# Moving DVE work of a two-layer graph network kernel to ACT and POOL and widening what stays

## The chip, the cores and the metric

The kernel runs on one core of a Trainium2 chip. The metric is the device time of one execution in microseconds (us). Engines are PE (matrix), DVE (vector), ACT (scalar), POOL (GpSimd) and SP (which here issues all DMAs).

## The reference, cut to what matters

There are 128 graphs of 128 nodes with 512 features and a 128x128 boolean adjacency each. Two layers follow each other; both see all of a graph.

```python
h = maximum(layernorm(x), 0)
m = h @ map_w.T + map_b                          # layer 0
n = m per head / norm(m per head)                # 8 heads of 64
cos_adj = (n @ n.T with masked entries 0) > 0.1
q, k = m @ q_w.T + q_b, m @ k_w.T + k_b
p = softmax(where(mask, NEG, q @ k.T / 8)) * keep
adj = cos_adj * p
out = relu((adj @ sem) @ gcn_W.T / (adj.sum(-1) + 1))
x = x + out
h = maximum(layernorm(x), 0)                     # layer 1: 4 heads of 64
x = x + softmax(where(adj, q1 @ k1.T / 8, -max)) @ v1 @ Wo + bo
```

Here `adj` of layer 0 serves as the mask itself (true is blocked), and `keep` is 0 for a node whose column 0 is blocked. Layer 1 uses the same matrix the other way round.

## The kernel before, in words

**Precision.** Every matmul of layer 0 and 1 is done in fp16 with operands split into an upper and a lower part (hi, lo): hi is an fp16 copy, lo is the fp32 value minus hi. Each product is three matmuls (hi hi, hi lo, lo hi). ACT makes the upper parts (functions named `..._upper`), DVE or POOL the lower parts (`..._lower`), and DMA transposes turn them.

**The pipeline.** The work is written out by hand as slots, one for each graph, and five engine programs walk the same slots. In slot t the engines work on layer 0 attention of graph t, on the projections of graphs t+1 to t+3 and on layer 1 of graphs t-1 to t-5. Projections are made for two graphs at a time, so even and odd slots differ: an even slot holds m, v and the layer 1 values, an odd slot holds q, k, the norms and directions, and the layer 1 queries and keys. Eight slots are one iteration of a hardware loop (14 iterations), and the rest is straight code. An even and the odd slot behind it are called a pair here.

**Banks.** Projections go through two PSUM banks in turn, in the order of `PROJ_UNITS` (L63): even slots m01, m23, wo, va, lv, vb, odd slots q01, q23, k01, lq, k23, wo, lk. With 13 units in a pair, a unit begins on PE only when the unit two places before it has been read out of its bank (semaphores `proj_out`). So k23 waits for the eviction of k01, wo for lq, lk for k23, lv for wo, vb for va. Who evicts: `features` on DVE (L946) for m, q and k, `v_features`, `lqk_lower`, `lv_lower` and `result` on DVE for the others.

**Order in an odd slot.** PE (L1441): scores, cosines, q01, q23, weighted sums of the graph before, l1 sums, norms, k01, lq, the two transposes of the inverse norms (`spread_inv_norm`, L1383), k23, wo, lk. DVE (L1103): `scores_mask`, `o1_rows(5)`, the q evictions, `gate`, `o1_rows(4)`, `norm_sums`, `attended`, `k_features(0)`, `residual`, `k_lower(0)`, `lqk_lower` of lq, `directions` 0 and 1, `directions_lower(0)`, `k_features(1)`, `directions_lower(1)`, `k_lower(1)`, `result`, `lqk_lower` of lk. ACT (L848): `x_rows`, `scores_exp`, `o1_upper(5)`, q upper parts, `e_upper`, `o1_upper(4)`, k upper part 0, lq upper part, `directions_upper` 0 and 1, `h1_rows`, k upper part 1, `h1_upper`, lk upper part. POOL (L689): `h1_lower`, `squares_last`, `keep_and_block`, `x_lower`, `o1_lower(5)`, `q_lower(0)`, `inverse_norms`, `q_lower(1)`, `e_lower`, `norm_l1`, `o1_lower(4)`.

**Order in an even slot.** DVE: `scores_mask`, `l1_mask(4)`, `l1_max(4)`, `m_features(0)`, `l1_mask(3)`, `gate`, `l1_max(3)`, `m_features(1)`, `attended`, `result`, `residual`, eviction of va, `x_stats`, `lv_lower`, `square_rest`, eviction of vb. ACT: `scores_exp`, `l1_exp(4)`, `e_upper`, `l1_exp(3)`, v, lv, `h1_rows`, `h1_upper`, v. POOL: `h1_lower`, `v_lower`, `keep_and_block`, `p1_lower(4)`, `e_lower`, `p1_lower(3)`, `squares`, `norm_l1`, `norm_l0`. SP follows with the transposes and loads of L520 to L540.

`norm_l1` (four small POOL instructions) needs the statistics at the end of `residual`; `h1_rows` on ACT needs `norm_l1`. In `attended` and `residual`, layer 0's output is scaled from PSUM into `x1` and the residual is then added in SBUF.

Of the kernel before, what the change touches and what calls it, by code (L numbers as in the profile page):

```python
# [39 lines left out]
P = 128  # L40
# [122 lines left out]
def build(nc, x, adj, map_w, map_b, q_w, q_b, k_w, k_b, gcn_map_w, gcn_map_b, gcn_W, Wq, Wk, Wv, Wo, bo, out):  # L163
# [13 lines left out]
    with ExitStack() as ctx:  # L177
# [27 lines left out]
        v_unscale = sb("v_unscale", [P, 2])  # L205
        y_scale = sb("y_scale", [P, 1])
# [78 lines left out]
        gain = sb("gain", [P, H])  # L285
        lmx = sb("lmx", [P, H1])
# [91 lines left out]
        gain_done = sem("gain_done")  # L378
# [169 lines left out]
        def _(pool):  # L548
# [72 lines left out]
            def keep_and_block(s):  # L621
                if s.has(1):
                    r = (s.n + 1) % 4
                    pool.wait_ge(a_in[r], s.at(lambda t: 16 * ((t + 1) // 4 + 1)))
                    wait(pool, x1_done, s.at(lambda t: t - 2))
                    settle(pool, settled_pool, s.i)
                    nc.gpsimd.tensor_scalar(keep[:, r:r + 1], adj_in[:, r, 0:1], -1.0, 1.0, ALU.mult,
                                            ALU.add).then_inc(kept, 1)
# [8 lines left out]
            def squares(s):  # L637
                if s.has(2):
                    u = s.proj("m23")
                    pool.wait_ge(proj_out[u.bank], u.before + 1)  # L640
                    if s.has(0):
                        pool.wait_ge(mix_full, s.mix("norm", back=1).full)
                    nc.gpsimd.tensor_tensor(sq_t[:, :, :], m_sb[:, :, :], m_sb[:, :, :], ALU.mult).then_inc(squared, 1)
# [18 lines left out]

# [26 lines left out]
            def slot(s):  # L689
                if s.odd:  # L690
# [8 lines left out]
                    e_lower(s)  # L699
                    norm_l1(s)  # L700
                    o1_lower(s, 4)
                else:
# [6 lines left out]
                    squares(s)  # L709
# [24 lines left out]
        def _(act):  # L734
# [10 lines left out]
            def scores_exp(s):  # L745
                if s.has(0):
                    wait(act, den_done, s.at(lambda t: t - 1))
                    for a in range(2):
                        half = slice(4 * a, 4 * a + 4)
                        act.wait_ge(neg_mx_done, s.at(lambda t: 2 * t + a + 1))  # L750
                        exp_rows(e_sb[:, half, :], neg_mx[:, half], 4, e_done, row_sum[:, s.n % 2, half])

            def l1_exp(s, behind):
                if s.has(-behind):
                    b = (s.n - behind) % 2
                    act.wait_ge(neg_lmx_done, s.at(lambda t: t - behind + 1))
# [72 lines left out]

            def directions_upper(s, g):  # L830
# [17 lines left out]
            def slot(s):  # L848
                if s.odd:
# [6 lines left out]
                    o1_upper(s, 4)  # L856
                    qk_upper(s, "k", k_sb, k_hl, 0, k_hi)
# [3 lines left out]
                    h1_rows(s)  # L861
                    qk_upper(s, "k", k_sb, k_hl, 1, k_hi)
                    h1_upper(s)
                    lqk_upper(s, "lk", lk_hl, LK)
                else:
# [3 lines left out]
                    l1_exp(s, 3)  # L869
                    v_upper(s, "va", 2)  # L870
# [23 lines left out]
        def _(dve):  # L894
            def max_rows(src, mxs, neg, mx_sem, neg_sem, count):

                nc.vector.tensor_reduce(mxs, src, AX_X, ALU.max).then_inc(mx_sem, 1)  # L897
                dve.wait_ge(mx_sem, count)
                nc.vector.tensor_scalar(neg, mxs, -SCALE, LOG_EXP_SCALE, ALU.mult, ALU.add).then_inc(neg_sem, 1)  # L899

            def scores_mask(s):
                if s.has(0):
# [3 lines left out]
                    for a in range(2):  # L906
                        half = slice(4 * a, 4 * a + 4)
                        nc.vector.scalar_tensor_tensor(  # L908
                            out=e_sb[:, half, :], in0=adj_in[:, s.n % 4, :].unsqueeze(1).broadcast_to([P, 4, P]),
                            scalar=-BLOCKED, in1=s_ps[:, a], op0=ALU.mult, op1=ALU.add).then_inc(masked, 1)  # L910
                        dve.wait_ge(masked, s.at(lambda t: 2 * t + a + 1))
                        max_rows(e_sb[:, half, :], mx[:, half], neg_mx[:, half], mx_done, neg_mx_done,
                                 s.at(lambda t: 2 * t + a + 1))

            def gate(s):
                if s.has(0):
                    dve.wait_ge(e_done, s.at(lambda t: 2 * t + 2))
# [19 lines left out]
            def l1_max(s, behind):  # L937
                if s.has(-behind):
# [3 lines left out]
                    wait(dve, p1_done, s.at(lambda t: t - behind - 1))  # L942
                    max_rows(p1_sb[:, b], lmx[:, :], neg_lmx[:, b, :], lmx_done, neg_lmx_done,
                             s.at(lambda t: t - behind + 1))
# [104 lines left out]
            def directions_lower(s, g):  # L1049

                if s.has(1):
                    cols = slice(g * P, (g + 1) * P)
                    dve.wait_ge(dir_hi, s.at(lambda t: t + 1 + g + 1))
                    nc.vector.tensor_tensor(dir_hl[:, 1, :, cols], m_sb[:, :, cols], dir_hl[:, 0, :, cols],
                                            ALU.subtract).then_inc(dir_lo, 1)

            def attended(s):

                if s.has(-1):
# [10 lines left out]
                    nc.vector.tensor_scalar(gain[:, :], inv_den[:, :], keep[:, (s.n - 1) % 4:(s.n - 1) % 4 + 1],  # L1070
                                            v_unscale[:, 0:1], ALU.mult, ALU.mult).then_inc(gain_done, 1)
                    dve.wait_ge(gain_done, s.at(lambda t: t))
                    for a in range(2):
                        ins = nc.vector.scalar_tensor_tensor(
                            out=x1[:, r, :].rearrange("p (c a d) -> p a c d", a=2, d=DK)[:, a],
                            in0=av(a)[:, :, 0:DK], scalar=0.0,
                            in1=gain[:, 4 * a:4 * a + 4].unsqueeze(2).broadcast_to([P, 4, DK]),
                            op0=ALU.max, op1=ALU.mult)
                    ins.then_inc(av_scaled, 1)

            def residual(s):
                if s.has(-1):
                    b, r = (s.n - 1) % 2, (s.n - 1) % 8
                    dve.wait_ge(av_scaled, s.at(lambda t: t))
                    dve.wait_ge(xres_in[b], s.at(lambda t: 16 * ((t - 1) // 2 + 1)))
                    nc.vector.tensor_tensor(x1[:, r, :], x1[:, r, :], xres[:, b, :], ALU.add).then_inc(x1_done, 1)  # L1086
# [16 lines left out]
            def slot(s):  # L1103
                scores_mask(s)
                if s.odd:
# [7 lines left out]
                    k_features(s, 0)  # L1113
                    residual(s)
# [10 lines left out]
                else:  # L1125
# [9 lines left out]
                    residual(s)  # L1135
# [33 lines left out]
            def other_scales():  # L1169
# [73 lines left out]
        def _(pe):  # L1243
# [245 lines left out]
```

## Time and profile before

| what | value |
|---|---|
| median of three runs (lowest, highest) | 3025.55 us (3017.62, 3028.49) |
| the profiled execution: time, span on the core | 3011.81 us, 3010.0 us |
| granted TensorE clock, mean | 0.976 |
| busy share PE, DVE, ACT, POOL | 88%, 82%, 53%, 65% |
| DMA engines, mean busy share | about 50% |

Busy times of PE are of overlapping matmuls and their ends are modelled, so pauses of PE are read best between the starts of its instructions. The idle time in brackets of a timeline row is what stood ahead of that instruction, with its releaser.

### The profile page before, as it was taken

The page shows a single profiled execution, that of the slowest core. Times are in us where ns is not written, and L with a number is a line of the kernel's source. Part 1 is how long each engine was busy: PE and PEld are TensorE (multiplying, and loading weights), DVE is VectorE, ACT ScalarE, POOL GpSimd, SP SyncE. Part 2 cuts the span into 40 slices and gives each one's busy share as a digit, 9 for nine tenths or more (in the row PEclk, how much of TensorE's full clock was granted, in tenths as well). Part 3 has the DMA queues.
Part 4 walks back from the last instruction along what each step waited for, and adds up shares of the span by engine and source line. Part 5 has one row for each costly group of instructions (what it writes and reads, how often), then busy time and mean ns, then how long its engine had stood idle before and what let it go on. Part 6 is the DMA issues. An engine that isn't in the chain of part 4 may idle for free. (4 is left out here: it accounts for less than half of the span.)

```text
span 3010.0 us, 86409 instructions
## 1 busy us (share of the span) xinstructions
PE 2659.2 (88%) x30682; PEld 2082.4 (69%) x30809; DVE 2480.6 (82%) x4224; ACT 1584.2 (53%) x4181; POOL 1970.7 (65%) x2268
## 2 busy tenths in 40 slices
PE   6789898998899898998989989898998988989995
PEld 3667776776776776776777777676776766767773
DVE  4488898888888788898888889788888888889884
ACT  1355555555555555555555555455555555555553
POOL 0576776766666676676776677676676766676662
PEclk8899999999999999999999999999999999999997
DMA  3245555555555554554555455454555555455543
GB/s 95 47 90 111 100 113 96 104 103 98 105 103 97 105 105 96 104 109 94 107 105 99 100 106 106 93 106 96 102 108 93 109 102 96 100 109 102 110 85 82
DMA packets 829205, 300.05 MB, mean 100 GB/s; under 512 B 772560, under 2 KB 778192, under 8 KB 828752
## 3 DMA queue, kind: packets, MB, share of 16 engines
q1 hardware_dynamic: 828752, 294.04, 50.4%
q8 instruction: 281, 4.60, 0.7%
q14 instruction: 172, 1.41, 0.2%
HBM read 75.80 MB, written 33.55 MB: 36 GB/s over the span
## 5 line engine op out<-in xcount | busy, mean ns | idle before, releaser
L741 ACT ACTIVATE e_ec<-e_ec,neg_mx 128x128 f32<-128x128 f32 x1024 | 396.5, 388 | 219.8 <-DVE neg_mx L899 210.0
L1318 PE MATMUL proj_ps<-w_v_hi,h_t 128*128 128x512 f16 x1024 | 326.1, 380 | 77.8 <-DVE v_rows_sb L979 74.6
L1310 PE MATMUL proj_ps<-h_t,w_m_hi 128*128 128x256 f16 x2048 | 351.6, 279 | 9.5 <-DMA h_t<-h_hl 9.5
L1310 PE MATMUL proj_ps<-h_t,w_k_hi 128*128 128x256 f16 x2048 | 346.2, 274 | 0.0
L1310 PE MATMUL proj_ps<-h_t,w_q_hi 128*128 128x256 f16 x2048 | 339.5, 273 | 0.0
L773 ACT ACTIVATE v_sb<-v_rows_sb 128x512 f16<-128x512 f32 x128 | 80.6, 630 | 470.9 <-DVE v_rows_sb L979 470.9
L597 POOL TENSOR_TENSOR e_ec<-e_ec 128x1024 f16<-128x1024 f32 x128 | 283.5, 2215 | 54.7 <-ACT e_ec L766 54.7
L1310 PE MATMUL proj_ps<-h_t,w_m_lo 128*128 128x256 f16 x1024 | 284.2, 278 | 0.0
L1310 PE MATMUL proj_ps<-h_t,w_k_lo 128*128 128x256 f16 x1024 | 280.9, 274 | 0.0
L1310 PE MATMUL proj_ps<-h_t,w_q_lo 128*128 128x256 f16 x1024 | 279.1, 273 | 0.0
L592 POOL TENSOR_TENSOR p_hl<-p_sb,p_hl 128x512 f16<-128x512 f32 x128 | 148.4, 1159 | 179.8 <-ACT p_hl L760 179.8
L1318 PEld LDWEIGHTS proj_ps<-w_v_hi,h_t 128*128 128x128 f16 x1024 | 99.9, 98 | 225.5 <-DVE v_rows_sb L979 91.5
L972 DVE TENSOR_TENSOR qk_hl<-qk_sb,qk_hl 128x512 f16<-128x512 f32 x128 | 143.4, 1120 | 131.8 <-ACT qk_hl L828 128.1
L580 POOL TENSOR_TENSOR h_hl<-h_sb,h_hl 128x512 f16<-128x512 f32 x128 | 148.9, 1163 | 137.1 <-ACT h_hl L801 137.1
L1310 PEld LDWEIGHTS proj_ps<-h_t,w_m_hi 128*128 128x128 f16 x2048 | 199.1, 100 | 42.9 <-issue 12.2
L908 DVE SCALAR_TENSOR_TENSOR e_ec<-adj_in,s_ps 128x512 f32<-128x512 uint8 x256 | 174.1, 680 | 59.7 <-issue 55.1
L1318 PE MATMUL proj_ps<-w_o_hi,o_t 128*128 128x512 f16 x512 | 175.0, 383 | 52.6 <-DVE lq_hl L997 45.1
L1310 PEld LDWEIGHTS proj_ps<-h_t,w_q_hi 128*128 128x128 f16 x2048 | 195.2, 98 | 28.5
L1310 PEld LDWEIGHTS proj_ps<-h_t,w_k_hi 128*128 128x128 f16 x2048 | 196.9, 98 | 22.7
L1310 PE MATMUL proj_ps<-h_t,w_lk_hi 128*128 128x256 f16 x1024 | 171.3, 273 | 40.1 <-DVE qk_sb L950 37.5
L1318 PE MATMUL proj_ps<-w_lv_hi,h_t 128*128 128x256 f16 x1024 | 178.8, 273 | 24.7 <-DVE ybuf L1099 24.7
L634 POOL TENSOR_SCALAR block<-adj_in 128x128 bf16<-128x128 uint8 x128 | 38.3, 299 | 246.4 <-DVE p_sb L931 241.2
(205 smaller groups left out, 8096.0 us busy)
## 6 DMA issues: line engine op xcount, KB each, us to landing
xa<-in_x_dram SPq DMA_DIRECT2D x128, 256.0 KB, 3.0
xres<-in_x_dram SPq DMA_DIRECT2D x128, 256.0 KB, 2.8
out_dram<-ybuf SPq DMA_DIRECT2D x128, 256.0 KB, 2.2
h_t<-h_hl SPq DMA_TRANSPOSE x256, 3.2
ec_t<-e_ec SPq DMA_TRANSPOSE x256, 3.2
adj_in<-in_adj_dram SPq DMA_DIRECT2D x128, 16.0 KB, 2.1
p_t<-p_hl SPq DMA_TRANSPOSE x128, 3.4
o_t<-o_hl SPq DMA_TRANSPOSE x128, 3.6
```

The lines of the kernel that those rows point to most:

```text
L580: nc.gpsimd.tensor_tensor(h1_hl[:, a, 1, :], h1_sb[:, a, :], h1_hl[:, a, 0, :], ALU.subtract).then_inc(h1_lo, 1)
L592: nc.gpsimd.tensor_tensor(p1_hl[:, b, 1], p1_sb[:, b], p1_hl[:, b, 0], ALU.subtract).then_inc(p1_lo, 1)
L597: nc.gpsimd.tensor_tensor(e_hl[:, 1], e_sb[:, :, :], e_hl[:, 0], ALU.subtract).then_inc(e_lo, 1)
L634: nc.gpsimd.tensor_scalar(block1[:, s.n % 4, :], adj_in[:, s.n % 4, :], -1.0, BLOCKED, ALU.add, ALU.mult).then_inc(blocked1, 1)
L741: ins = nc.scalar.activation(e[:, h, :], e[:, h, :], ACT.Exp, bias=neg[:, h:h + 1], scale=SCALE, accum_out=sums[:, h:h + 1])
L773: nc.scalar.activation(v_sb[:, 0, (s.n + ahead) % 4, :, 0:DK], v_rows_sb[:, s.n % 2 + ahead - 2, :].rearrange("p (h d) -> p h d", h=H), AC ...
L908: nc.vector.scalar_tensor_tensor(out=e_sb[:, half, :], in0=adj_in[:, s.n % 4, :].unsqueeze(1).broadcast_to([P, 4, P]), scalar=-BLOCKED, in ...
L972: nc.vector.tensor_tensor(k_hl[:, 1, c, :], k_sb[:, c, :], k_hl[:, 0, c, :], ALU.subtract).then_inc(k_lo, 1)
L1310: ins = nc.tensor.matmul(out, w[a][:, i, c * P:(c + 1) * P], h[:, :, b, i, :], start=n == 0, stop=n == len(passes) - 1)
L1318: ins = nc.tensor.matmul(ps, h[:, a, i, :], w[b][:, i, :], start=first and n == 0, stop=n == len(passes) - 1)
```

## The change

- Layer 0 mask and row maximum are made once over 128x1024 instead of twice over 128x512.
- The negated maxima (`neg_mx`, `neg_lmx`), which are the biases of the exponentials, are made by ACT (`Copy` with scale and bias) instead of DVE; `lmx` gets two buffers.
- `k_features` moves from DVE to ACT, as two 128x256 `Identity` activations for each half. On ACT, part 0 stands behind `o1_upper(4)`, part 1 behind `h1_rows`.
- `squares` moves from POOL to ACT (even slot, behind `l1_exp(3)`).
- `directions_lower` moves from DVE to POOL, between `e_lower` and `norm_l1`; `m_features` now waits for it.
- `attended` drops the `gain` instruction; it scales PSUM in place with `keep` (which now carries the unscale factor) and `inv_den`, then adds the residual straight from PSUM into `x1`; `residual` keeps only the statistics (`x1_stats`).

```diff
@@ POOL
+            def directions_lower(s, g):
+                if s.has(1):
+                    cols = slice(g * P, (g + 1) * P)
+                    pool.wait_ge(dir_hi, s.at(lambda t: t + 1 + g + 1))
+                    nc.gpsimd.tensor_tensor(dir_hl[:, 1, :, cols], m_sb[:, :, cols], dir_hl[:, 0, :, cols],
+                                            ALU.subtract).then_inc(dir_lo, 1)
@@ POOL slot, odd
                     e_lower(s)
+                    directions_lower(s, 0)
+                    directions_lower(s, 1)
                     norm_l1(s)
@@ POOL slot, even
-                    squares(s)
@@ ACT
-                    for a in range(2):
-                        half = slice(4 * a, 4 * a + 4)
-                        act.wait_ge(neg_mx_done, s.at(lambda t: 2 * t + a + 1))
-                        exp_rows(e_sb[:, half, :], neg_mx[:, half], 4, e_done, row_sum[:, s.n % 2, half])
+                    act.wait_ge(mx_done, s.at(lambda t: t + 1))
+                    nc.scalar.activation(neg_mx[:, :], mx[:, :], ACT.Copy, bias=LOG_EXP_SCALE, scale=-SCALE).then_inc(neg_mx_done, 1)
+                    act.wait_ge(neg_mx_done, s.at(lambda t: t + 1))
+                    exp_rows(e_sb[:, :, :], neg_mx[:, :], H, e_done, row_sum[:, s.n % 2, :])
...
+            def k_features(s, half):
+                if s.has(1):
+                    u = s.proj(f"k{2 * half}{2 * half + 1}")
+                    act.wait_ge(proj_full, u.full)
+                    wait(act, k_lo, s.at(lambda t: t + half))
+                    for c in (2 * half, 2 * half + 1):
+                        ins = nc.scalar.activation(k_sb[:, c, :], proj_ps[:, u.bank, c % 2 * 2 * P:(c % 2 + 1) * 2 * P],
+                                                   ACT.Identity, bias=bias_k[:, c:c + 1], scale=unscale[:, K:K + 1])
+                    ins.then_inc(proj_out[u.bank], 1)
+            def squares(s):
...
+                    nc.scalar.activation(sq_t[:, :, :], m_sb[:, :, :], ACT.Square).then_inc(squared, 1)
@@ ACT slot, odd
                     o1_upper(s, 4)
+                    k_features(s, 0)
                     qk_upper(s, "k", k_sb, k_hl, 0, k_hi)
                     lqk_upper(s, "lq", lq_hl, LQ)
                     directions_upper(s, 0)
                     directions_upper(s, 1)
                     h1_rows(s)
+                    k_features(s, 1)
                     qk_upper(s, "k", k_sb, k_hl, 1, k_hi)
@@ DVE, scores_mask
+                    nc.vector.scalar_tensor_tensor(
+                        out=e_sb[:, :, :], in0=adj_in[:, s.n % 4, :].unsqueeze(1).broadcast_to([P, H, P]),
+                        scalar=-BLOCKED, in1=s_ps[:, :, :, :].rearrange("p a b n -> p (a b) n"), op0=ALU.mult,
+                        op1=ALU.add).then_inc(masked, 1)
+                    dve.wait_ge(masked, s.at(lambda t: t + 1))
+                    nc.vector.tensor_reduce(mx[:, :], e_sb[:, :, :], AX_X, ALU.max).then_inc(mx_done, 1)
@@ DVE, m_features
+                    wait(dve, dir_lo, s.at(lambda t: t + 2))
@@ DVE, attended
-                    nc.vector.tensor_scalar(gain[:, :], inv_den[:, :], keep[:, (s.n - 1) % 4:(s.n - 1) % 4 + 1],
-                                            v_unscale[:, 0:1], ALU.mult, ALU.mult).then_inc(gain_done, 1)
...
+                        nc.vector.scalar_tensor_tensor(
+                            out=av(a)[:, :, 0:DK], in0=av(a)[:, :, 0:DK], scalar=keep[:, (s.n - 1) % 4:(s.n - 1) % 4 + 1],
+                            in1=inv_den[:, 4 * a:4 * a + 4].unsqueeze(2).broadcast_to([P, 4, DK]),
+                            op0=ALU.mult, op1=ALU.mult).then_inc(av_scaled, 1)
...
+                        ins = nc.vector.scalar_tensor_tensor(
+                            out=x1[:, r, :].rearrange("p (c a d) -> p a c d", a=2, d=DK)[:, a], in0=av(a)[:, :, 0:DK], scalar=0.0,
+                            in1=xres[:, b, :].rearrange("p (c a d) -> p a c d", a=2, d=DK)[:, a], op0=ALU.max, op1=ALU.add)
-                    nc.vector.tensor_tensor(x1[:, r, :], x1[:, r, :], xres[:, b, :], ALU.add).then_inc(x1_done, 1)
@@ DVE slot, odd
                     attended(s)
-                    k_features(s, 0)
-                    residual(s)
+                    x1_stats(s)
                     k_lower(s, 0)
                     lqk_lower(s, "lq", lq_hl, LQ, 0)
                     directions(s, 0)
                     directions(s, 1)
-                    directions_lower(s, 0)
-                    k_features(s, 1)
-                    directions_lower(s, 1)
                     k_lower(s, 1)
@@ PE, scores
-                    wait(pe, av_scaled, s.at(lambda t: t - 1))
+                    wait(pe, x1_done, s.at(lambda t: t - 1))
```

## Rows read from the trace of the kernel before

**Rows 1.** The page, busy time of each engine with its share of the span.

```profile
PE 2659.2 (88%) x30682; PEld 2082.4 (69%) x30809; DVE 2480.6 (82%) x4224; ACT 1584.2 (53%) x4181; POOL 1970.7 (65%) x2268
```

**Rows 2.** Timeline of PE, 1582 to 1670 us (start us, busy us, instruction, idle before).

```profile
1582.78 0.84 PE L1328 MATMUL s_ps<-qk_hl 64*128 64x128 f16 x24
...
1596.36 0.28 PE L1318 MATMUL proj_ps<-w_lv_hi,h_t 128*128 128x256 f16 x1 [0.54 <-DVE ybuf L1099]
...
1598.88 0.27 PE L1318 MATMUL proj_ps<-w_lv_hi,h_t 128*128 128x256 f16 x1
1600.66 0.39 PE L1318 MATMUL proj_ps<-w_v_hi,h_t 128*128 128x512 f16 x1 [1.51 <-DVE v_rows_sb L979]
...
1603.72 0.84 PE L1328 MATMUL s_ps<-qk_hl 64*128 64x128 f16 x24
...
1622.44 0.38 PE L1318 MATMUL proj_ps<-w_o_hi,o_t 128*128 128x512 f16 x1 [1.37 <-DVE lq_hl L997]
...
1624.78 0.39 PE L1310 MATMUL proj_ps<-h_t,w_lk_hi 128*128 128x256 f16 x2 [0.88 <-DVE qk_sb L950]
...
1627.50 0.84 PE L1328 MATMUL s_ps<-qk_hl 64*128 64x128 f16 x24
...
1669.86 0.84 PE L1328 MATMUL s_ps<-qk_hl 64*128 64x128 f16 x24
```

**Rows 3.** Groups of DVE instructions by shape (busy us, mean ns, idle before).

```profile
L1086 DVE TENSOR_TENSOR x<-x,xres 128x512 f32<-128x512 f32 x128 | 175.9, 1374 | 0.1
...
L908 DVE SCALAR_TENSOR_TENSOR e_ec<-adj_in,s_ps 128x512 f32<-128x512 uint8 x256 | 174.1, 680 | 59.7 <-issue 55.1 <-PE s_ps L1328 2.0
L919 DVE SCALAR_TENSOR_TENSOR e_ec<-c_ps,e_ec 128x1024 f32<-128x1024 f32 x128 | 155.4, 1214 | 5.6 <-ACT e_ec L741 5.6
...
L899 DVE TENSOR_SCALAR neg_mx<-mx 128x4 f32<-128x4 f32 x256 | 133.9, 523 | 8.9
L1070 DVE TENSOR_SCALAR gain<-inv_den,keep,v_unscale 128x8 f32<-128x8 f32 x128 | 113.0, 883 | 4.7
L1074 DVE SCALAR_TENSOR_TENSOR x<-s_ps,gain 128x256 f32<-128x256 f32 x256 | 96.7, 419 | 4.4
```

**Rows 4.** Timeline of DVE in the odd slot that starts at 1603.72 us.

```profile
1619.57 1.84 DVE L972 TENSOR_TENSOR qk_hl<-qk_sb,qk_hl 128x512 f16<-128x512 f32 x1 [2.14 <-ACT qk_hl L828]
...
1622.00 1.27 DVE L1045 TENSOR_TENSOR m_sb<-m_sb,mix_ps 128x512 f32<-128x512 f32 x2
```

**Rows 5.** Timeline of ACT in the same odd slot.

```profile
1618.60 0.42 ACT L820 ACTIVATE o_hl<-o_sb 128x256 f16<-128x256 f32 x1 [4.86 <-DMA o_t<-o_hl]
```

**Rows 6.** Timeline of POOL: `norm_l1` of an even slot, first and last, then `e_lower`.

```profile
1599.71 0.19 POOL L669 TENSOR_SCALAR ve<-mv 128x1 f32<-128x1 f32 x1 [1.92 <-DVE mv L1092]
...
1600.96 0.19 POOL L674 TENSOR_TENSOR shift<-nm,rstd 128x1 f32<-128x1 f32 x1
...
1618.74 2.13 POOL L597 TENSOR_TENSOR e_ec<-e_ec 128x1024 f16<-128x1024 f32 x1
```

**Rows 7.** Groups of ACT and POOL instructions by shape, columns as in Rows 3.

```profile
L828 ACT ACTIVATE qk_hl<-qk_sb 128x512 f16<-128x512 f32 x256 | 152.0, 617 | 15.3 <-DVE qk_sb L950 11.2
L766 ACT ACTIVATE e_ec<-e_ec 128x1024 f16<-128x1024 f32 x128 | 135.3, 1057 | 59.1 <-DVE e_ec L919 56.9
L793 ACT ACTIVATE h_sb<-x,shift,rstd 128x512 f32<-128x512 f32 x128 | 102.9, 804 | 57.2 <-POOL shift L674 57.2
...
L886 ACT ACT_TABLE_LOAD x1 | 1.3, 1283 | 5.1 <-PE proj_ps L1264 5.1
...
L618 POOL TENSOR_TENSOR qk_hl<-qk_sb,qk_hl 128x512 f16<-128x512 f32 x128 | 149.6, 1169 | 2.2 <-ACT qk_hl L828 2.2
```

**Rows 8.** Stretches of 2 us: length, PE busy (instructions), granted clock, DMA share, GB/s.

```profile
152.00:154.00 2.00, 0.14 (x2) 1.00 0.77 262
...
156.00:158.00 2.00, 1.64 (x9) 0.60 0.03 8
158.00:160.00 2.00, 2.00 (x12) 0.54 0.00 0
```

More of the change, by code:

```diff
@@ L284, in build @@
         inv_den = sb("inv_den", [P, H])
-        gain = sb("gain", [P, H])
-        lmx = sb("lmx", [P, H1])
+        lmx = sb("lmx", [P, 2, H1])
         neg_lmx = sb("neg_lmx", [P, 2, H1])
@@ L626, in keep_and_block @@
                     settle(pool, settled_pool, s.i)
[L627 removed]
+                    nc.gpsimd.tensor_scalar(keep[:, r:r + 1], adj_in[:, r, 0:1], v_unkept[:, :], v_unscale[:, 0:1], ALU.mult,
                                             ALU.add).then_inc(kept, 1)
@@ L635, in keep_and_block @@
                                             ALU.mult).then_inc(blocked1, 1)
[L637 to L643, printed above, removed]
             def squares_last(s):
@@ L755, in l1_exp @@
                     b = (s.n - behind) % 2
+                    act.wait_ge(lmx_done, s.at(lambda t: t - behind + 1))
+                    nc.scalar.activation(neg_lmx[:, b, :], lmx[:, b, :], ACT.Copy, bias=LOG_EXP_SCALE, scale=-SCALE).then_inc(neg_lmx_done, 1)
                     act.wait_ge(neg_lmx_done, s.at(lambda t: t - behind + 1))
@@ L828, in qk_upper @@
                     nc.scalar.activation(dst[:, 0, c, :], src[:, c, :], ACT.Copy).then_inc(done, 1)
+            def k_features(s, half):
[8 more added lines that the diff above has]
+            def squares(s):
+                if s.has(2):
+                    u = s.proj("m23")
+                    act.wait_ge(proj_out[u.bank], u.before + 1)
+                    if s.has(0):
+                        act.wait_ge(mix_full, s.mix("norm", back=1).full)
+                    nc.scalar.activation(sq_t[:, :, :], m_sb[:, :, :], ACT.Square).then_inc(squared, 1)
             def directions_upper(s, g):
@@ L894, in _ @@
         def _(dve):
[L895 to L899, printed above, removed]
             def scores_mask(s):
@@ L905, in scores_mask @@
                     wait(dve, e_lo, s.at(lambda t: t))
[L906 to L913, printed above, removed]
+                    nc.vector.scalar_tensor_tensor(
[4 more added lines that the diff above has]
+                    nc.vector.tensor_reduce(mx[:, :], e_sb[:, :, :], AX_X, ALU.max).then_inc(mx_done, 1)
             def gate(s):
                 if s.has(0):
-                    dve.wait_ge(e_done, s.at(lambda t: 2 * t + 2))
+                    dve.wait_ge(e_done, s.at(lambda t: t + 1))
                     dve.wait_ge(c_full, s.at(lambda t: t + 1))
@@ L941, in l1_max @@
                     dve.wait_ge(mix_out[u.bank], u.before + 1)
-                    wait(dve, p1_done, s.at(lambda t: t - behind - 1))
-                    max_rows(p1_sb[:, b], lmx[:, :], neg_lmx[:, b, :], lmx_done, neg_lmx_done,
-                             s.at(lambda t: t - behind + 1))
+                    wait(dve, neg_lmx_done, s.at(lambda t: t - behind - 1))
+                    nc.vector.tensor_reduce(lmx[:, b, :], p1_sb[:, b], AX_X, ALU.max).then_inc(lmx_done, 1)
             def features(s, name, dst, c0, factor, bias):
@@ L1069, in attended, with x1_stats @@
                     dve.wait_ge(kept, s.at(lambda t: t))
[L1070 to L1072 removed]
                     for a in range(2):
[L1074 to L1081 removed]
+                        nc.vector.scalar_tensor_tensor(
+                            out=av(a)[:, :, 0:DK], in0=av(a)[:, :, 0:DK], scalar=keep[:, (s.n - 1) % 4:(s.n - 1) % 4 + 1],
+                            in1=inv_den[:, 4 * a:4 * a + 4].unsqueeze(2).broadcast_to([P, 4, DK]),
+                            op0=ALU.mult, op1=ALU.mult).then_inc(av_scaled, 1)
+                    dve.wait_ge(xres_in[b], s.at(lambda t: 16 * ((t - 1) // 2 + 1)))
+                    for a in range(2):
+                        dve.wait_ge(av_scaled, s.at(lambda t: 2 * (t - 1) + a + 1))
+                        ins = nc.vector.scalar_tensor_tensor(
+                            out=x1[:, r, :].rearrange("p (c a d) -> p a c d", a=2, d=DK)[:, a], in0=av(a)[:, :, 0:DK], scalar=0.0,
+                            in1=xres[:, b, :].rearrange("p (c a d) -> p a c d", a=2, d=DK)[:, a], op0=ALU.max, op1=ALU.add)
+                    ins.then_inc(x1_done, 1)
+            def x1_stats(s):
                 if s.has(-1):
[L1083 to L1086 removed]
+                    r = (s.n - 1) % 8
                     dve.wait_ge(x1_done, s.at(lambda t: t))
@@ L1134, in slot @@
                     result(s)
-                    residual(s)
+                    x1_stats(s)
                     v_features(s, "va", 0)
@@ L1365, in weighted_sums @@
                     pe.wait_ge(v_lo, s.at(lambda t: t))
-                    wait(pe, masked, s.at(lambda t: 2 * t + 2) if s.has(0) else 0)
+                    wait(pe, masked, s.at(lambda t: t + 1) if s.has(0) else 0)
                     for p in range(H):
```

18 lines of the change are left out of this document (6 added, 12 removed).

## The prediction

> **What bounds the kernel now.** I read the page first. PE is busy 88% and DVE 82% [rows 1], so PE has the longest work and DVE the next. Then I read the timeline of PE through one pair of slots, since the 128 graphs are 64 pairs, of which I let three go to the start-up and the end and count 61. The reader should see the starts of the scores at 1582.78, 1603.72, 1627.50 and, a pair later, 1669.86 [rows 2]: an even slot of 20.94 us, an odd one of 23.78, and a next pair of 42.36. Pairs alternate, so the mean is 43.5. Inside a slot PE pauses only where a projection waits for its bank. In the even slot these are lv, waiting for `result` on DVE (bracket 0.54), and vb, waiting for the eviction of va on DVE (bracket 1.51; the last matmul ahead starts at 1598.88, and matmuls of this width follow in 0.11, so 1.67 are lost) [rows 2]. Both are at the end of a long DVE queue. In the odd slot they are wo, waiting for `lqk_lower`, 1.37, and lk, waiting for `k_features(1)`, 0.88 [rows 2]. So PE bounds, and what can be won is these handoffs: 2.4 us in the even slot (1.67 and about 0.7), 0.3 at the l1 scores behind it, and some 2.2 in the slow odd slot. The packed even slot is then 20.94 - 2.4 - 0.3, about 18.3.
>
> DVE is late partly by work and partly by blocking. `gain` is 8 elements wide and takes 883 ns on average, `neg_mx` is 4 wide and takes 523, and the SBUF-only residual addition takes 1374, while the 512-wide mask that reads PSUM takes 680 [rows 3]. `k_lower` reads two SBUF tiles and took 1.84 while POOL's `e_lower` ran from 1618.74 to 1620.87 [rows 4, 6]: it ended 0.54 behind it. Narrow work on SBUF operands stands behind POOL, work on PSUM does not.
>
> **DVE work removed, per pair.** Two masks of 0.68 become one of 1.21, by the 1024-wide `gate` [rows 3]; the maxima, of the same widths, shrink alike: 0.3 and 0.3. Four `neg_mx` at 0.52 go: 2.1. Two `gain` at 0.88 go: 1.8. Two residual additions at 1.37 become four 256-wide operations at 0.42 on PSUM: 1.1 [rows 3]. Two k evictions and two lower directions, 512 wide, at about 0.7 each: 2.8. In all over 8 us of DVE. In the even slot this is what the two handoffs lack: up to the va eviction DVE loses one `gain` and its blocking, the blocking of the residual and the `neg` instructions, over 3 us against 2.4. I take both pauses of the even slot as gone, with 0.1 left: even slot 18.4. The next to be late there is PE itself.
>
> **ACT and POOL work added.** The exponentials now wait for the whole maximum, about 1 us later than the first half did, plus a `Copy` 8 wide. In the even slot `gate` is held by the DVE queue to about the same time, so nothing is taken; without that cover it is 1 us. `Square` 1024 wide is 1.06, by the copy of that width [rows 7], and stands in ACT's idle stretch before va; if not covered, 1.06. The k eviction is not shown on ACT. Below: the 512-wide copy in one piece, 0.62; above: two full `h1_rows`, 1.61 [rows 7]. I take `h1_rows` less 256 elements: 0.80 - (1.06 - 0.62)/2 = 0.58 each, 1.1 for two with their overlap. A lower direction on POOL is 1.17, by `q_lower` [rows 7].
>
> **The path that is made longer.** This decides. Before, lk needed only `k_features(1)` on DVE, behind one lower direction. Now that eviction stands on ACT behind `h1_rows`, which waits for `norm_l1` on POOL, which is queued behind both lower directions, which wait for ACT's upper ones, which wait for DVE's `directions`, which wait for PE's transposes (14.6 us into the slot). Queued behind the waiting POOL are also `o1_lower(4)` and behind the waiting ACT the second k part and `h1_upper`; they have a slot to spare. Counted from the start of the scores:
> - `o1_upper(4)` ran at 14.88 (1618.60 - 1603.72) [rows 5], after a DMA issued by SP. `k_features(0)` is now behind it. Shorter even slots let POOL's first lower parts and so that DMA come earlier; I take 13.2, eviction done at 14.6, upper k at 15.1. k23 needs the bank at 14.6. If the DMA gains nothing, k23 waits 1.7.
> - `k_lower(0)` then meets `e_lower` on POOL, which begins at 15.0. Ahead of it, `k_lower` ends near 15.8; behind it at 17.7, as in [rows 4]. `directions` follow after the lq lower part. They started at 18.28 (1622.00) [rows 4]; early they would start at 16.4. I take 16.8, nearer the early end because the DMA comes earlier.
> - `directions`, both: 1.27 [rows 4], to 18.1. Upper 0 ends at about 18.1, upper 1 at 18.8. Lower 0 and 1 on POOL, 2 x 1.17: to 20.6. `norm_l1`: 1599.71 to 1601.15, 1.44 [rows 6], to 22.05. `h1_rows` 0.80, to 22.9. Eviction 1.1, to 24.0.
> - lk starts at 24.0 instead of 21.06 (1624.78 - 1603.72), and its own 2.72 (to 1627.50) [rows 2] end the slot at 26.8. PE's work before it ends at about 18.7, so a single pause of 5 us opens.
>
> Pair: 18.4 + 26.8 = 45.2, against 43.5: +1.7. With the early and late ends of the `directions` it is 44.8 to 46.7.
>
> **The clock.** At 152 to 155 us PE did almost nothing (0.14 of 2 us busy), and afterwards the granted clock was 0.60 and 0.54, against 1.00, over two stretches of 2 us [rows 8]: the lower of its two levels, 1.2 GHz, for most of them, 0.80 + 0.92 = 1.7 us of full-speed work lost. The pause that I forecast is longer. Cost per pair: from 0 (no fall) to 1.7; I take 1.1, since part of a slow stretch can lie in the pause itself. The Trainium skill's "TensorE: Matmul & The Clock Gate" (section "HAM oscillation — how this bites in real kernels") says that a loop with a long wait in each turn returns to a slow clock each time and pays half the slow time; by it alone the clock costs half of whatever is slow, every pair. By this rule, the trace agrees.
>
> **The sum.** +1.7 + 1.1 = +2.8 a pair, times 61: +171 us. The profiled execution is 3011.81, so 3183; the median of the runs shown stands 14 above it, so about 3195. A measurement of this kernel tells about 0.5% from no change.
>
> **Rivals.**
> - **The clock stays up** (0.17). +1.7 x 61 = 104: 3130. For it: the 1.7 us pauses at vb cost no clock. Against: [rows 8].
> - **Faster** (0.14): the chain to lk is overlapped better than I count, lk starts no later than now, while the even slot's waits go. 18.4 + 23.8 = 42.2, -1.3 x 61 = -79: about 2945. It decides at lk's start 22.3 us into the odd slot, without any loss of clock; mine is 24.0. Against it: eight dependent steps behind the transposes, each with a row.
> - **`k_lower(0)` falls behind `e_lower` in every pair** (0.07): 1.5 later: +92 more, 3290.
> - **A table load on ACT at each switch to Square and back** (0.04). The trace shows one load, of 1283 ns, in the whole run with Copy, Relu and Exp [rows 7]; two in a pair on the path are 2.6 x 61 = 157 more: 3350. The Trainium skill's "ScalarE: Activation LUTs" (section "Table sets: the hidden batching unit") lists copy, identity and relu as present in every set, not Square; with its drain a switch would be 2.66 us, by an estimate from that page twice as much.
> - **The change does not relieve DVE** (0.04): the PSUM forms wait as the others did; even slots keep their 2.4 us: +146 more, 3340. Against: the PSUM mask has a mean of 680 ns with POOL busy 65% [rows 1, 3].
>
> **How the numbers follow.** My case has 0.54. "Same" takes the edges of the clock case (0.03) and of the faster case (0.02): 0.05. Faster 0.12, slower 0.83. The range 3060 to 3290 takes in the ends of the `directions`, the clock from 0 to 1.7 and the late order; it leaves out the faster case and the two dearest.
>
> **What the changed profile would show.** Right: PE's lk behind a pause of 4 to 6 us released by ACT's k eviction; `h1_rows` waiting for POOL's shift; vb and lv without a wait; neg copies near 0.2 us; DVE below 70%; clock rows of 0.5 in odd slots. Wrong: lk starting before 22.3, even slots still over 20, table loads in number, or POOL finishing the lower directions before 19 us.

## The result and the profile after

The changed kernel takes 3254.37 us (median of four runs, 3249.60 to 3259.94) against 3021.59: a ratio of 1.077, 95% interval 1.074 to 1.080, slower by 233 us. The profiled execution has a span of 3258.1 us and a mean granted clock of 0.929 (0.976 before). The first rows of its page, to set beside [rows 1]:

```profile
span 3258.1 us, 86155 instructions
...
PE 2769.4 (85%) x30809; PEld 2151.9 (66%) x30809; DVE 1953.6 (60%) x3329; ACT 1815.1 (56%) x4757; POOL 1963.0 (60%) x2332
```

DVE lost 527 us of work and the kernel became slower. The DVE groups by shape, beside [rows 3] (busy us, mean ns, idle before):

```profile
L923 DVE SCALAR_TENSOR_TENSOR e_ec<-adj_in,s_ps 128x1024 f32<-128x1024 uint8 x128 | 155.8, 1217 | 85.6 <-issue 50.5 <-PE s_ps L1328 35.1
L983 DVE TENSOR_TENSOR qk_hl<-qk_sb,qk_hl 128x512 f16<-128x512 f32 x128 | 146.4, 1144 | 583.1 <-ACT qk_hl L829 583.0
L1074 DVE SCALAR_TENSOR_TENSOR s_ps<-s_ps,keep,inv_den 128x256 f32<-128x256 f32 x256 | 113.2, 488 | 4.6
...
L1081 DVE SCALAR_TENSOR_TENSOR x<-s_ps,xres 128x256 f32<-128x256 f32 x256 | 95.5, 415 | 0.0
```

`gain` and the SBUF residual are gone, and what replaces them runs at 488 and 415 ns. But DVE now stands idle 583 us in all ahead of `k_lower` (L983), for its upper part on ACT. What moved to ACT and POOL, from the same view of these engines:

```profile
L838 ACT ACTIVATE qk_sb<-proj_ps,bias_k,unscale 128x256 f32<-128x256 f32 x256 | 128.4, 551 | 5.0 <-PE proj_ps L1310 5.0
L794 ACT ACTIVATE h_sb<-x,shift,rstd 128x512 f32<-128x512 f32 x128 | 103.4, 808 | 216.6 <-POOL shift L672 216.6
...
L848 ACT ACTIVATE sq_t<-m_sb 128x1024 f32<-128x1024 f32 x64 | 66.6, 1041 | 13.9 <-DVE m_sb L964 13.9
L748 ACT ACTIVATE neg_mx<-mx 128x8 f32<-128x8 f32 x128 | 26.2, 205 | 267.5 <-DVE mx L928 267.5
...
L909 ACT ACT_TABLE_LOAD x1 | 1.3, 1283 | 4.9 <-PE proj_ps L1264 4.9
L658 POOL TENSOR_TENSOR dir_hl<-m_sb,dir_hl 128x512 f16<-128x512 f32 x128 | 144.8, 1152 | 109.0 <-ACT dir_hl L857 108.9
```

The timeline of PE through one odd slot and the even slot behind it answers to [rows 2]:

```profile
1585.52 0.84 PE L1328 MATMUL s_ps<-qk_hl 64*128 64x128 f16 x24
...
1600.93 0.39 PE L1310 MATMUL proj_ps<-h_t,w_k_hi 128*128 128x256 f16 x2 [0.74 <-ACT qk_sb L838]
...
1610.67 0.58 PE L1310 MATMUL proj_ps<-h_t,w_lk_hi 128*128 128x256 f16 x2 [5.26 <-ACT qk_sb L838]
...
1615.02 0.84 PE L1328 MATMUL s_ps<-qk_hl 64*128 64x128 f16 x24
...
1633.36 0.84 PE L1328 MATMUL s_ps<-qk_hl 64*128 64x128 f16 x24
```

This even slot takes 18.34 us instead of 20.94, with no pause at lv or vb. The odd slot takes 29.50 instead of 23.78: lk starts 25.15 us behind the scores (21.06 before), behind a bracket of 5.26, and then takes 4.35 to the next scores where it took 2.72. From the first scores to the last of 128, 63.5 pairs, a pair takes on average (3184.17 - 132.94)/63.5 = 48.05 us, against (2939.76 - 129.35)/63.5 = 44.26. That is 3.79 a pair, 243 us over 64 pairs, of 248 in the spans.

The releasers of that pause, in the timelines of DVE, ACT and POOL in this slot, beside [rows 4 to 6]:

```profile
1601.57 1.44 DVE L983 TENSOR_TENSOR qk_hl<-qk_sb,qk_hl 128x512 f16<-128x512 f32 x1 [3.66 <-ACT qk_hl L829]
1602.93 0.74 DVE L1008 SCALAR_TENSOR_TENSOR lq_hl<-proj_ps,unscale,lq_hl 128x512 f16<-128x512 f32 x1
1603.59 1.27 DVE L1056 TENSOR_TENSOR m_sb<-m_sb,mix_ps 128x512 f32<-128x512 f32 x2
```

```profile
1599.54 0.42 ACT L821 ACTIVATE o_hl<-o_sb 128x256 f16<-128x256 f32 x1 [4.08 <-DMA o_t<-o_hl]
1599.86 1.01 ACT L838 ACTIVATE qk_sb<-proj_ps,bias_k,unscale 128x256 f32<-128x256 f32 x2
...
1604.30 1.23 ACT L857 ACTIVATE dir_hl<-m_sb 128x512 f16<-128x512 f32 x2 [2.19 <-DVE m_sb L1056]
1608.81 0.81 ACT L794 ACTIVATE h_sb<-x,shift,rstd 128x512 f32<-128x512 f32 x1 [3.29 <-POOL shift L672]
1609.53 1.00 ACT L838 ACTIVATE qk_sb<-proj_ps,bias_k,unscale 128x256 f32<-128x256 f32 x2
```

```profile
1600.33 2.13 POOL L596 TENSOR_TENSOR e_ec<-e_ec 128x1024 f16<-128x1024 f32 x1
1605.00 2.26 POOL L658 TENSOR_TENSOR dir_hl<-m_sb,dir_hl 128x512 f16<-128x512 f32 x2 [2.54 <-ACT dir_hl L857]
1607.35 0.19 POOL L667 TENSOR_SCALAR ve<-mv 128x1 f32<-128x1 f32 x1
...
1608.59 0.19 POOL L672 TENSOR_TENSOR shift<-nm,rstd 128x1 f32<-128x1 f32 x1
```

The reader can follow the chain down: `directions` on DVE to 1604.86, upper parts on ACT, lower parts on POOL to 1607.26, `norm_l1` to 1608.78, `h1_rows` to 1609.62, the k eviction to 1610.53, lk at 1610.67. Last, stretches of 2 us (length, PE busy, granted clock, DMA share, GB/s), beside [rows 8]:

```profile
1605.00:1607.00 2.00, 0.41 (x2) 1.00 0.05 10
1607.00:1609.00 2.00, 0.00 (x0) 1.00 0.00 0
1609.00:1611.00 2.00, 0.33 (x2) 0.91 0.00 0
1611.00:1613.00 2.00, 2.00 (x12) 0.50 0.00 0
1613.00:1615.00 2.00, 2.00 (x14) 0.74 0.60 178
```

The granted clock is full through the pause and falls to 0.50 just as PE has work again: the lower level, 1.2 GHz. It falls there in each of the 61 odd slots behind the start-up, after pauses of 3.1 to 5.3 us ahead of lk.

### The profile page after: what moved, and what is told of

The parts are those of the page before. It is cut to its first block, busy times and chain, and to the rows that moved or that the text cites. A ratio compares the mean times of both kernels' runs of the same rounds, so it can differ in the third digit from the quotient of the medians.

```text
span 3258.1 us, 86155 instructions
## 1 busy us (share of the span) xinstructions
PE 2769.4 (85%) x30809; PEld 2151.9 (66%) x30809; DVE 1953.6 (60%) x3329; ACT 1815.1 (56%) x4757; POOL 1963.0 (60%) x2332
## 4 chain that ended last, share of the span: by engine, by line
PE 37%; POOL 15%; issue 13%; ACT 13%; DVE 9%; DMA 6%; SPq 6%; ACTq 0%; DVEq 0%; POOLq 0%
PE proj_ps L1310 20%; PE proj_ps L1318 11%; DMA o_t<-o_hl 5%; POOL dir_hl L658 3%; ACT qk_sb L838 3%; SPq L508 3%; ACT e_ec L740 2%; POOL inv_norm L645 2%; DVE sq_rest L1048 2%; POOL e_ec L596 2%; POOL h_hl L610 2%; PE mix_ps L1328 2%; ACT h_hl L814 1%; POOL qk_hl L617 1%; SPq L517 1%
## 5 line engine op out<-in xcount | busy, mean ns | idle before, releaser
L1310 PE MATMUL proj_ps<-h_t,w_lk_hi 128*128 128x256 f16 x1024 | 287.7, 383 | 293.3 <-ACT qk_sb L838 293.3
L983 DVE TENSOR_TENSOR qk_hl<-qk_sb,qk_hl 128x512 f16<-128x512 f32 x128 | 146.4, 1144 | 583.1 <-ACT qk_hl L829 583.0
L1310 PEld LDWEIGHTS proj_ps<-h_t,w_lk_hi 128*128 128x128 f16 x1024 | 133.1, 135 | 372.3 <-issue 176.7
L596 POOL TENSOR_TENSOR e_ec<-e_ec 128x1024 f16<-128x1024 f32 x128 | 281.2, 2197 | 18.3 <-ACT e_ec L767 18.2
L794 ACT ACTIVATE h_sb<-x,shift,rstd 128x512 f32<-128x512 f32 x128 | 103.4, 808 | 216.6 <-POOL shift L672 216.6
L658 POOL TENSOR_TENSOR dir_hl<-m_sb,dir_hl 128x512 f16<-128x512 f32 x128 | 144.8, 1152 | 109.0 <-ACT dir_hl L857 108.9
L923 DVE SCALAR_TENSOR_TENSOR e_ec<-adj_in,s_ps 128x1024 f32<-128x1024 uint8 x128 | 155.8, 1217 | 85.6 <-issue 50.5
L645 POOL TENSOR_TENSOR inv_norm<-sq_sum,minus_half 128x16 f32<-128x16 f32 x64 | 186.4, 2913 | 22.0 <-DVE sq_sum L1042 22.0
```

The source lines that it names most:

```text
L596: nc.gpsimd.tensor_tensor(e_hl[:, 1], e_sb[:, :, :], e_hl[:, 0], ALU.subtract).then_inc(e_lo, 1)
L658: nc.gpsimd.tensor_tensor(dir_hl[:, 1, :, cols], m_sb[:, :, cols], dir_hl[:, 0, :, cols], ALU.subtract).then_inc(dir_lo, 1)
L794: nc.scalar.activation(h1_sb[:, a, :], x1[:, (s.n - 1) % 8, :], ACT.Relu, bias=shift1[:, 0:1], scale=rstd1[:, 0:1]).then_inc(h1_done, 1)
L923: nc.vector.scalar_tensor_tensor(out=e_sb[:, :, :], in0=adj_in[:, s.n % 4, :].unsqueeze(1).broadcast_to([P, H, P]), scalar=-BLOCKED, in1=s ...
L983: nc.vector.tensor_tensor(k_hl[:, 1, c, :], k_sb[:, c, :], k_hl[:, 0, c, :], ALU.subtract).then_inc(k_lo, 1)
L1310: ins = nc.tensor.matmul(out, w[a][:, i, c * P:(c + 1) * P], h[:, :, b, i, :], start=n == 0, stop=n == len(passes) - 1)
```

## The experiments

The ratio is always to the kernel before on the same chip.

### One swap on ACT

```diff
-                    h1_rows(s)
                     k_features(s, 1)
+                    h1_rows(s)
```

> The changed kernel with one swap on ACT in the odd slot: k_features(1) ahead of h1_rows. My theory (PE's lk waits for the k eviction, which waits through h1_rows for norm_l1 behind the lower directions on POOL): the eviction follows the upper directions, lk starts about 21.1 us into the odd slot instead of 25.2, its pause falls to under 2 us and the clock stays up: pair 47.6 to about 42.3, so 2920 to 2960 us. Rival 1 (POOL or ACT is simply overloaded by what moved there): the time stays over 3150. Rival 2 (the k eviction on ACT is itself the cost, wherever it stands): 3100 to 3200.

Measured: 2955.73 us, ratio 0.979 (0.974 to 0.984). One swap of two ACT steps takes back all of the loss and more, so neither the load of ACT and POOL nor the ACT eviction as such made it. lk starts at 18.9 in 24 odd slots and near 21.0 in 37, 20.2 on average. The waits of PE show what became late next:

```profile
PE s_ps L1328 <- DVE qk_hl L983: 111.7, 64, 4.3
PE proj_ps L1310 <- ACT qk_sb L838: 51.4, 58, 1.5
```

The scores now wait for `k_lower(1)`, whose upper part is still behind `h1_rows`.

### The k evictions back on DVE

```diff
 ACT:
-                    k_features(s, 0)
-                    k_features(s, 1)
 DVE:
                     attended(s)
+                    k_features(s, 0)
                     x1_stats(s)
...
                     directions(s, 1)
+                    k_features(s, 1)
                     k_lower(s, 1)
```

> The changed kernel with only the two k evictions back on DVE, part 0 behind attended, part 1 behind directions(1). My theory: lk depends on neither h1_rows nor POOL any more, starts near 20.2 us into the odd slot, k23 waits for nothing, even slots stay at 18.3: pair near 41.3, 2850 to 2900 us, under the kernel before. Rival (DVE relief is worth little, the loss comes from POOL's longer chain): about 3020 or above.

Measured: 2892.57 us, 0.958 (0.954 to 0.963). lk starts 18.6 us behind the scores in most slots, earlier than the expected 20.2, but the odd slot still takes 23.3, not the 21.3 that 18.6 and lk's own 2.7 would give: the same wait for `k_lower(1)` stands ahead of the scores. The expectation missed that second end of the chain. Its time came out right by luck: lk was earlier than it said, and the wait that it left out took that back.

```profile
1537.70 0.84 PE L1321 MATMUL s_ps<-qk_hl 64*128 64x128 f16 x24 [1.93 <-DVE qk_hl L974]
```

### Matmuls into the pause

```diff
                     output(s)
+                    keep_clock(s)   # waits x1_done >= t, then 18 x
+                    # matmul(s_ps[:, 0], w_m[0][:, 0, 0:P], w_m[0][:, 0, :])
                     lqk_part(s, "lk", w_lk)
```

> The changed kernel with 18 extra 512-wide matmuls into the scores' PSUM tile on PE between wo and lk in each odd slot (3.9 us of work inside the 5 us pause; the results are overwritten by the scores). If the fall of the granted clock after the pause costs time by itself: lk takes 2.7 us instead of up to 5, about 1.6 us less in most odd slots, 3140 to 3180 us, granted clock near 0.98. Rival (the clock costs nothing on the path): within 20 us of 3254, or above it by the extra work.

Measured: 3181.09 us, 1.055 (1.051 to 1.060), granted clock 0.979. This is 1 us beyond the expected range. Adding 3.9 us of matmuls to each odd slot saves 73 us:

```profile
1668.27 4.05 PE L1445 MATMUL s_ps<-w_m_hi 128*128 128x512 f16 x18
1673.70 0.38 PE L1310 MATMUL proj_ps<-h_t,w_lk_hi 128*128 128x256 f16 x2 [1.38 <-ACT qk_sb L838]
...
1676.41 0.84 PE L1328 MATMUL s_ps<-qk_hl 64*128 64x128 f16 x24
```

lk takes 2.71 again instead of 4.35. So the fall of the clock is a cost of its own, 73/64 = 1.1 us a pair on the path. The granted clocks alone would say more: (1 - 0.929) x 3258 = 231 us of full speed lost against (1 - 0.979) x 3178 = 67, which is 165 us less, and 73 of them were won. Over half of what the slow stretches lose did not lengthen the run.

### The norm first on POOL

```diff
+                    norm_l1(s)
                     directions_lower(s, 0)
                     directions_lower(s, 1)
-                    norm_l1(s)
```

> The changed kernel with norm_l1 ahead of both directions_lower on POOL. My theory: h1_rows no longer waits for the lower directions but still runs ahead of the k eviction: upper direction 1 at 20.0, h1_rows to 20.8, eviction to 21.8, lk at 22.0 us; pause about 3 us, clock partly kept: 2950 to 3030 us. Rival (the ACT queue, not POOL's order, makes the pause): over 3150.

Measured: 2971.97 us, 0.985 (0.981 to 0.989). lk starts 21.7 us into most odd slots and takes 2.72 in them: the pause is 1.84 us on average (112.4 over 61), and the clock stays up behind it in 58 of 61. The order of POOL's queue alone is worth 282 us.

### k on DVE, and k's upper part ahead of h1_rows

```diff
-                    h1_rows(s)
                     qk_upper(s, "k", k_sb, k_hl, 1, k_hi)
+                    h1_rows(s)
```

> The kernel with k evictions on DVE (2893 us) and, on ACT, k's second upper part ahead of h1_rows. In that kernel the next scores waited 1.9 us in nearly every odd slot for k_lower(1), whose upper part stood behind h1_rows, which waits for POOL. Theory: the wait goes, odd slots take 21.4 to 21.8 us instead of 23.3, 2770 to 2800 us. Rival (k_lower(1) now meets the lower directions on POOL at the SBUF operands and is held until they end): odd slots stay over 22.5, 2840 us or more.

Measured: 2895.34 us, 0.958 (0.955 to 0.960), the same as without the swap (2893). The expectation was wrong. The rival had the time (2840 or more), but not the reason: odd slots do take 21.4 us where nothing else disturbs them, but most even slots now take 19.8 or more. The wait went on to the layer 1 scores, for lk's lower part:

```profile
PE mix_ps L1321 <- DVE lk_hl L999: 92.3, 51, 2.6
```

On ACT lk's upper part is behind `h1_rows` too. Three steps that end in a wait of PE were behind `h1_rows` (k's eviction, k's upper part, lk's upper part), and taking one out only hands the wait to the next; the head of that queue, `norm_l1`, has to be early.

### The kernel before with one part of the change

Only the k evictions on ACT, at their places in the change:

```diff
-DVE: k_features(s, 0) ... k_features(s, 1)
+ACT: o1_upper(s, 4); k_features(s, 0) ... h1_rows(s); k_features(s, 1)
```

> The kernel before with only the k evictions moved to ACT, behind o1_upper(4) and behind h1_rows; lower directions stay on DVE, so norm_l1 on POOL is early. Theory: h1_rows ends about 21 us into the odd slot and the eviction at 22, and with the later k part 0 about 23: lk starts at 22 to 23.5 instead of 20.2 on average, DVE's own pauses in even slots stay: 3080 to 3180 us. Rival (the k eviction on ACT costs nothing unless POOL's chain is longer too): within 0.5% of 3021.

Measured: 3143.00 us, 1.041 (1.039 to 1.043). lk starts at 21.9 in nearly all slots, k23 waits 1.1 us on average for part 0, and vb keeps its pause.

Only the lower directions on POOL:

```diff
-DVE: directions_lower(s, 0) ... directions_lower(s, 1)
+POOL: e_lower(s); directions_lower(s, 0); directions_lower(s, 1); norm_l1(s)
+DVE, m_features: wait(dve, dir_lo, s.at(lambda t: t + 2))
```

> The kernel before with only directions_lower moved to POOL; k stays on DVE. lk is then free of the long chain, but k's second upper part on ACT is behind h1_rows, which waits for norm_l1 behind the lower directions: the next scores start 25 to 26 us into the odd slot instead of 23.8 or 21.8. Theory: 1.5 to 2.5 us a pair, 3100 to 3180 us. Rival (DVE is relieved by 1.4 us a pair and that outweighs): below 3006 us.

Measured: 3115.05 us, 1.031 (1.030 to 1.033). The wait is where it was expected, at the scores:

```profile
PE s_ps L1328 <- DVE qk_hl L982: 151.7, 64, 4.5
```

All the rest of the change, without these two moves:

```diff
 # of the changed kernel: k_features and directions_lower back on DVE
 # at the places they had in the kernel before
```

> All of the change except its two moves in the odd slot: k evictions and lower directions stay on DVE; mask and maximum are 1024 wide, negated maxima and squares on ACT, residual from PSUM. Theory: this part alone is a gain: even slots 18.3 instead of 20.8 us, odd slots 21.4 to 22.5, 2780 to 2840 us. Rival (part of the slowdown comes from the later exponentials or the PSUM residual): 2900 us or more.

Measured: 2817.86 us, 0.932 (0.931 to 0.934). PE is busy 94% of the span; slots are 18.3 and 21.6 us, disturbed mostly where the hardware loop turns round. This is the good half of the change: -205 us. The two moves add 121 and 93 to the kernel before when made singly; were all independent, the sum would be 3031. The changed kernel is at 3254. The 223 us between come from the parts acting together: the two moves put their steps on one chain and lengthen the pause until the clock falls, which is 73 of them. How much of the rest either move would cost singly beside the relief is known for the lower directions alone (2893 against 2818, 75 us); the k evictions on ACT with the relief and without the other move were not run, so what they cost alone there stays open.

Only the new `attended`, in short:

```diff
-gain = inv_den * keep * v_unscale; x1 = max(av, 0) * gain; ...; x1 += xres
+av = av * keep * inv_den (in PSUM); x1 = max(av, 0) + xres
```

> The kernel before with only the new attended: no gain, scaling in place in PSUM, residual from PSUM. Theory (narrow and SBUF-only DVE work stands behind POOL): in even slots gain's 1.5 us and the residual's 2.1 us become four short operations on PSUM, some 2 us earlier for va's eviction, so the vb pause goes: even slots near 19.0 instead of 20.7; odd slots little changed: 2900 to 2940 us. Rival (DVE is bound by its sum of work, of which this is a tenth): 2980 us or more.

Measured: 2880.59 us, 0.953 (0.949 to 0.956), 19 us below the expected range; even slots 18.5. Only the wide mask with the negated maxima on ACT, in short:

```diff
-2 x (mask 512, max 512, neg_mx on DVE), exponentials in halves
+mask 1024, max 1024, neg_mx and neg_lmx on ACT, 8 exponentials behind
```

> The kernel before with only the 1024-wide mask and maximum and the negated maxima on ACT; gain, residual, squares, k and lower directions as before. Theory: DVE gains 2 us a pair of blocked neg_mx, but mostly ahead of gate, where the q evictions and the now later exponentials hold it; the even slot's pauses behind attended stay: 2990 to 3030 us. Rival (neg_mx's blocking was as costly as gain's): 2900 to 2960 us.

Measured: 2956.57 us, 0.979 (0.976 to 0.983). The expectation was wrong by 33 us at its near end, and the time is the rival's (2900 to 2960): even slots fell to 18.5 here too, although `gain` and the residual are still blocked in them, as its DVE timeline shows:

```profile
1526.99 1.81 DVE L1063 TENSOR_SCALAR gain<-inv_den,keep,v_unscale 128x8 f32<-128x8 f32 x1
...
1530.17 2.12 DVE L1079 TENSOR_TENSOR x<-x,xres 128x512 f32<-128x512 f32 x1
```

Either relief is enough for the even slot's evictions; in the odd slots each leaves waits (21.6 and 23.6 us are common with the new `attended`, 22.4, 23.7 and 24.4 with the wide mask). The totals add up here, -141 and -66 being -207, against -205 for both with the squares, but not because they are independent. Each alone takes the same 2.1 us off the common even slot (20.6 to 18.5), and both together 2.3. The odd slots, 23.3 us on average before, are 23.2 and 23.7 with one part and 22.2 with both: what the second part adds is won there.

### What fixes it

k evictions on DVE and the norm first on POOL, with the lower directions left on POOL:

```diff
 # k_features on DVE, and on POOL:
+                    norm_l1(s)
                     directions_lower(s, 0)
                     directions_lower(s, 1)
-                    norm_l1(s)
```

> The changed kernel with k evictions on DVE and norm_l1 ahead of the lower directions on POOL, which stay there. Theory: what made the k-on-DVE kernels wait (2893 and 2895 us) was h1_rows standing behind norm_l1 behind the lower directions; with norm_l1 first neither the scores (via k's upper part) nor the l1 scores (via lk's upper part) wait: odd slots 21.5 to 22, 2810 to 2840 us. Rival (lower directions on POOL cost by themselves, through its queue or the SBUF operands shared with DVE): 2870 us or more.

Measured: 2799.71 us, 0.927 (0.924 to 0.931): the fastest of all, and below the expected 2810. Slots are 18.0 and 21.7. The order of `norm_l1` and the lower directions on POOL is worth 93 us here (2893 against 2800). Against leaving the lower directions on DVE (2818), the move costs 75 us ahead of `norm_l1` and wins 18 behind it.

Nothing moved between engines, only the two swaps:

```diff
 POOL: norm_l1 ahead of directions_lower
 ACT:  k_features(s, 1) ahead of h1_rows
```

> The changed kernel with nothing moved between engines, only two swaps of order: norm_l1 ahead of the lower directions on POOL, and k_features(1) ahead of h1_rows on ACT. Theory: the first swap alone left a pause of 1.9 us ahead of lk (2972 us), the second alone left 1.7 us ahead of the scores, for k_lower(1) (2956 us); together lk starts near 20.2 us on average into the odd slot and k's upper part follows at once: odd slots 22.5 to 23.8, 2840 to 2890 us. Rival (the ACT eviction's 1 us and the wait of k23 for part 0 cost what DVE's did not): 2900 us or more.

Measured: 2898.49 us, 0.958 (0.955 to 0.961), 8 above the expected range and at the edge of the rival. Odd slots take 21.8 or 23.8 in most cases, and PE still waits 57.2 us for ACT's evictions in all. The ACT eviction does cost something against DVE's, 99 us here, once the order is right. The traces show where. With the eviction on ACT, k's first upper part comes later: `k_lower(0)` begins 2.02 us behind the start of `o1_upper(4)`, against 0.97 with the eviction on DVE. So it begins ahead of POOL's `e_lower` in 21 of 61 slots, against 57 of 61. lk starts at 18.9 in such slots and at 21.1 in the others, 20.3 on average, against 18.8 with k on DVE.

## Why the prediction was right

**Direction and mechanism.** Predicted 3195, range 3060 to 3290; measured 3254. The pause is ahead of lk, released by ACT's eviction, with `h1_rows` waiting for POOL's shift, as the profile was to show. The even slot was forecast at 18.4 and took 18.34.

**The terms of the odd slot.** Counted from the scores at 1585.52, forecast and measured: `k_features(0)` done 14.6 and 15.35; `directions` begun 16.8 and 18.07; lower parts done 20.6 and 21.74; `norm_l1` 1.44 and 1.43; eviction 1.1 and 1.00; lk 24.0 and 25.15. The step that was mis-sized is the start of `directions`, which I put at 16.8, nearer the early end, because the DMA comes earlier. The DMA does come earlier: `o1_upper(4)` starts at 13.2 on average, just the figure taken, against 14.1 before. But k's first eviction now stands between it and the upper part. The forecast's own numbers, upper k at 15.1 and `e_lower` at 15.0, already named the late order, and 16.8 went against them. lk starts at 23.0 in 19 of 61 slots and near 25.1 or later in 42; nothing lies between. These are the two orders at that point, and 0.1 us parts them. In a steady slot `e_lower` begins at 14.8; `k_lower(0)` began at 14.78 at the latest in the early slots and at 14.82 at the earliest in the late ones, by the time at which `o1_upper(4)` was let go by its DMA, from 10.6 to 15.6. In an early one (scores at 1782.60, lk at 1805.68) DVE came first and POOL was the one held:

```profile
1797.12 0.88 DVE L983 TENSOR_TENSOR qk_hl<-qk_sb,qk_hl 128x512 f16<-128x512 f32 x1 [2.13 <-ACT qk_hl L829]
```

```profile
1797.42 2.58 POOL L596 TENSOR_TENSOR e_ec<-e_ec 128x1024 f16<-128x1024 f32 x1
```

The rival "`k_lower(0)` behind `e_lower` in every pair" (3290) was thus true of two pairs in three, and the result lies between it and the forecast. The late order moved lk by 2.1 us (23.0 to 25.1), where the rival had 1.5.

**The clock.** I took 1.1 us a pair; the filler run gave 1.1. Locally the fall costs more: lk takes 4.85 us to the next scores on average, against 3.17 with the filler, but lk starts at 24.5 on average instead of 25.0, since the early order is met in 19 of 61 slots and with the filler in 3. That the slow stretch lets the other engines get ahead and so makes the early order more frequent is a guess. The rival "the clock stays up" is out: in all 61 slots the granted clock is down while lk runs, 0.50 to 0.78 over its first 2 us. The Trainium skill's "TensorE: Matmul & The Clock Gate" (section "HAM oscillation — how this bites in real kernels") says that such a loop starts slow again in every turn; this is what the trace shows. It prices the fall at half of the slow time, which is the 165 us above; the filler run gave 73, and the measurement decides.

**The sum.** +3.8 us a pair instead of +2.8. By means over 61 odd slots and the even slots behind them, lk's start moved by +4.3 (20.2 to 24.5), the stretch from lk to the scores by +1.7 (3.1 to 4.9), the even slot by -2.2 (21.3 to 19.1, with the slots in which the hardware loop turns round, which take 20 to 25). The forecast had about +3.9, +1.1 and -2.4. So in the run itself 0.4 of the miss lies in lk's start, which is the late order, 0.6 in a slow stretch that was longer than taken and 0.2 in the even slots. With the filler, where the clock stays up and the late order is nearly always met, a pair took 2.6 more than before against the +1.7 forecast without the clock; counted that way, the late order is 0.9 and the clock the 1.1 that was taken.

**The other rivals.** The table load is out: there is one in the run, with Square in use. That DVE would not be relieved is out: 488 and 415 ns, and the even slots. The faster case needed lk at 22.3; in the 61 slots it never started before 22.98. The swap of two steps brought it to 20.2 on average at 2956 us, close to the 2945 worked out for that case.

**What was right with less reason.** I counted over 3 us of DVE relief as just enough for the 2.4 of the even slot, by `gain` and the residual being unblocked. The wide mask alone, with both still blocked, does it too. Which of its savings reaches the eviction of va was not traced. The DVE work removed was sized well: 527 us in all is 8.2 a pair, against the forecast's "over 8".

## What to carry to other kernels

Before moving a step to an idle engine, list what stands behind its new place in that queue and follow each to the bound engine: here a move that won 18 us behind `norm_l1` cost 75 ahead of it. Busy shares don't show this: DVE fell from 82% to 60% while the kernel lost 7.7%. After the first fix look at the waits again, since a queue with three users hands the wait from one to the next until its head is early.

## What the runs showed of the hardware

A pause of 3.1 to 5.3 us on PE in each pair of slots, about 48 us, was followed each time by a fall of the clock to its lower level, while one of 1.6 to 2.1 us (the norm first) was followed by none in 58 of 61 slots. The fall came at the end of the pause. Independent matmuls into a PSUM tile that is overwritten later held the clock up and saved 73 us.

Where a DVE operation on two SBUF tiles and a POOL operation met, the one that started second ended late: `k_lower` took 0.69 us alone and up to 2.67 when it began just behind `e_lower`, and `e_lower` took 2.58 to 2.65 instead of 2.13 when it began just behind `k_lower`. Under 0.1 us in who starts first decided between lk at 23.0 and at 25.1, in the slots of one and the same execution. A 128x256 activation from PSUM with bias and scale read from tiles took 551 ns (two in a row 1.00 us).
